# A CIN tower on one core: gathers one group ahead of their products in place of two, half of w1's split moved behind the first products, late weights moved behind the second group's operands

**Profile.** The page is one execution under the profiler, slowest core; times in us unless marked ns, Lnnn a source line. Parts: engine busy times, 40 slices in busy tenths (PEclk is TensorE's granted clock), DMA queues, the critical chain, the costliest instruction groups (busy, mean ns, idle before and its releaser), DMA issues.

```text
span 665.4 us, 11940 instructions
## 1 busy us (share of the span) xinstructions
PE 629.3 (95%) x2825; PEld 497.2 (75%) x2825; DVE 532.4 (80%) x1198; ACT 499.9 (75%) x1601; POOL 497.2 (75%) x463
## 2 busy tenths in 40 slices
PE   0768979999999999999999999999999999999998
PEld 0345758787878878787879878787879788787767
DVE  1772958999895698999896798999895898989950
ACT  3163858888885688888885798888885798888951
POOL 6868898888888898888888888888888869450000
PEclk9996979999999999999999999999999999999999
DMA  7438440321303040312213050402213040000000
GB/s 235 131 86 267 131 116 18 82 53 30 105 10 124 5 129 2 77 56 58 76 11 122 5 129 3 111 21 69 65 27 107 2 129 2 0 1 0 1 0 1
DMA packets 51623, 43.20 MB, mean 65 GB/s; under 512 B 36953, under 2 KB 40588, under 8 KB 51437
## 3 DMA queue, kind: packets, MB, share of 16 engines
q1 hardware_dynamic: 46081, 40.22, 21.3%
q0 software_dynamic: 5120, 1.29, 2.2%
q10 hardware_dynamic: 364, 1.12, 0.5%
HBM read 40.67 MB, written 1.94 MB: 64 GB/s over the span
## 4 chain that ended last, share of the span: by engine, by line
PE 70%; POOL 15%; issue 5%; POOLq 0%; ACT 0%
PE bank L567 17%; PE bank L569 16%; PE bank L568 16%; POOL emb L407 6%; PE g_ps L590 5%; POOL pairs L264 5%; PE g_ps L580 4%; PE x_ps L528 2%; PE x_ps L529 2%; PE x_ps L530 2%; POOL pair_low L447 2%; POOL pair_high L445 2%; PE x_ps L522 1%; PE turn_ps L507 1%; PE bank L627 1%
## 5 line engine op out<-in xcount | busy, mean ns | idle before, releaser
L721 ACT ACTIVATE terms<-bank,x_tokens 128x128 f32<-128x128 f32 x1472 | 459.0, 509 | 114.5 <-PE bank L569 104.8
L567 PE MATMUL bank<-w_high,x_high 128*128 128x512 f32 (+1 forms) x640 | 276.1, 431 | 1.1 <-DVE x_low L858 1.0
L895 DVE SCALAR_TENSOR_TENSOR chain<-bank,x_tokens,chain 128x128 f32<-128x128 f32 x768 | 218.6, 342 | 47.8 <-PE bank L569 46.2
L569 PE MATMUL bank<-w_high,x_low 128*128 128x512 f32 (+1 forms) x640 | 250.3, 391 | 0.0
L568 PE MATMUL bank<-w_low,x_high 128*128 128x512 f32 (+1 forms) x640 | 250.0, 391 | 0.0
L874 DVE TENSOR_REDUCE x<-terms 128x64 f32<-128x1600 f32 x128 | 231.5, 1809 | 0.4
L567 PEld LDWEIGHTS bank<-w_high,x_high 128*128 128x128 f32 x640 | 121.4, 190 | 35.3 <-issue 5.7
L568 PEld LDWEIGHTS bank<-w_low,x_high 128*128 128x128 f32 x640 | 121.6, 190 | 30.3 <-issue 4.1
L569 PEld LDWEIGHTS bank<-w_high,x_low 128*128 128x128 f32 x640 | 121.0, 189 | 25.9
L407 POOL DMA_INDIRECT emb<-in_tables,ids_block x120 | 115.2, 960 | 31.5 <-issue 28.0
L264 POOL TENSOR_TENSOR pairs<-pairs,firsts 117x512 f32<-117x512 f32 x90 | 116.8, 1298 | 5.6 <-DMA fields_twice<-x_scratch 4.4
(11 more groups left out here) (61 smaller groups left out, 344.4 us busy)
## 6 DMA issues: line engine op xcount, KB each, us to landing
pairs<-x_scratch SPq DMA_DIRECT2D x46, 468.0 KB
firsts<-x_scratch SPq DMA_DIRECT2D x16, 234.0 KB
w<-in_w SPq DMA_DIRECT2D x4, 624.0 KB, 6.0
fields_twice<-x_scratch SPq DMA_DIRECT2D x32, 78.0 KB
w<-in_w SPq DMA_DIRECT2D x1, 2496.0 KB, 14.4
pairs<-x_scratch SPq DMA_DIRECT2D x30, 78.0 KB
emb<-in_tables,ids_block POOLq DMA_INDIRECT x120
x_scratch<-emb SPq DMA_DIRECT2D x32, 40.0 KB
```

Source lines behind the costliest of these rows:

```text
L567: nc.tensor.matmul(ps, high, w1_high[:, ws], start=True, stop=False)
L569: nc.tensor.matmul(ps, low, w1_high[:, ws], start=False, stop=True).then_inc(s_y, 1)
L721: ins = nc.scalar.activation(terms[t % 2][:, :, ACT_FIELDS.index(i)], bank[k % RING][:, S * r:S * (r + 1)], ACT.Copy, scale=x0_tokens[t // ...
L895: ins = nc.vector.scalar_tensor_tensor(sums, block_ps, x0_i, b1_row[:, :] if step == 0 else v, ALU.mult, ALU.add)
```

**Starting point.**

| what | before |
|---|---|
| median of three runs | 666.46 us |
| the profiled execution: its own time / its span | 667.2 us / 665.4 us |
| PE busy | 629.3 us (95%), 2825 matmuls |
| DVE, ACT, POOL busy | 532.4, 499.9, 497.2 us |
| longest waits of PE (waits view) | 20.3 us at the start, 7.1 us and 5.1 us for POOL's products and splits |

**Task.**

```python
e = jnp.stack([tbl_0[ids[:, 0]], ..., tbl_38[ids[:, 38]]], axis=1)      # 512 x 39 x 16
x0 = xk = e
for idx, s in enumerate([128, 128, 128]):
    w = weights[idx].reshape(39, fk, s)                                  # fk = 39, 128, 128
    out = jnp.einsum('bid,bjd,ijs->bsd', x0, xk, w) + biases[idx][None, :, None]
    outs.append(out); xk = out
z = jnp.sum(jnp.concatenate(outs[1:], axis=1), axis=-1)
h = jnp.concatenate([z, dense_ctx], axis=1)
h = jnp.maximum(h @ W_top1 + b_top1, 0.0)
h = jnp.maximum(h @ W_top2 + b_top2, 0.0)
y = h @ W_top3
```

**Modification.** Ten early gathers for group 3 are gone; inside the loop, the gathers that stand among the chunks of group g are for group g + 1 in place of g + 2, five behind chunk 0 and five behind chunk 1. In group 1 the last gathers for group 2 stand behind chunk 2 in place of chunk 3, and are four in place of three. VectorE does two of the four parts of w1's split behind the first group's products, and the spread and the split of w0 behind layer 1's first tile. SyncE waits for the last operands of group 1 before it issues w2 and the other late weights.

```diff
@@ SyncE
             bring_group(0, 0)
             bring_group(0, 1)
             sp.wait_ge(s_w1l, SPLITS)
+            sp.wait_ge(s_load[PARTS - 1][1], 16 * LOAD_DMAS[PARTS - 1])
             sp.dma_start(w2[:, :], a["w2"]).then_inc(s_w2, 16)
@@ GpSimd
                 nc.gpsimd.tensor_copy(ids_block[:, 0:groups * GATHERS],
-                                      ids_all[:, bass.ds((n * GROUPS + 4) * GATHERS, groups * GATHERS)])\
+                                      ids_all[:, bass.ds((n * GROUPS + 3) * GATHERS, groups * GATHERS)])\
...
-            early_gathers(2, range(0, 7))
+            early_gathers(2, range(0, 6))
             pool.wait_ge(s_mask, 2 * GROUP_TILES)
             pool.wait_ge(s_prod, CHUNKS)
             for c in range(CHUNKS):
...
-                if c == WHOLE:
-                    early_gathers(2, range(7, GATHERS))
+                if c == WHOLE - 1:
+                    early_gathers(2, range(6, GATHERS))
             spread_rows(0, 1)
-            early_gathers(3, range(GATHERS))
...
-                            if more:
+                            if more or g == 2:
                                 k = (g - 2) * GATHERS + j
-                                gather(g + 2, j, ids_block[:, k:k + 1], s_gather[g % 2])
+                                gather(g + 1, j, ids_block[:, k:k + 1], s_gather[(g + 1) % 2])
...
+                    if g == 2:
+                        lists()
                     for c in range(CHUNKS):
-                        if g == 2 and c == 3 and more:
-                            lists()
                         products(nc.gpsimd, *group_of(n, g), c)
                         if c in SPLIT_CHUNKS:
                             split(*group_of(n, g), c)
-                        gathers({3: range(2), 4: range(2, 5)}.get(c, ()))
+                        gathers({0: range(5), 1: range(5, GATHERS)}.get(c, ()))
                     spread_rows(*group_of(n, g))
-                    gathers(range(5, GATHERS))
@@ TensorE: the wait for w0's low part
+                    pe.wait_ge(s_w0l, 1)
                     pe.wait_ge(s_plow, (q - 1) * len(SPLIT_CHUNKS) + (at + 1))
...
-            pe.wait_ge(s_w0l, 1)
@@ VectorE
-            for c in range(SPLITS):
+            for c in range(SPLITS // 2):
                 split_w1(c)
...
             for c in range(CHUNKS):
                 products(nc.vector, 0, 0, c)
-            dve.wait_ge(s_w0h, 1)
-            nc.vector.tensor_tensor(w0_low[:, :, :], ..., ALU.subtract).then_inc(s_w0l, 1)
+            for c in range(SPLITS // 2, SPLITS):
+                split_w1(c)
+            dve.wait_ge(s_fhigh, 1)
+            x1_columns(0, slice(0, TILE)).then_inc(s_flow, 1)
+            dve.wait_ge(s_x1h, 1)
+            x1_columns(0, slice(TILE, GROUP)).then_inc(s_x1l, 1)
...
+            tile_work(0, 0, True)
 
             dve.wait_ge(s_tokens, 1)
             dve.wait_ge(s_mask, 2 * GROUP_TILES)
             nc.vector.tensor_tensor(spread[0][:, :, 0:FIELDS, :], ..., ALU.mult).then_inc(s_spread, 1)
-            dve.wait_ge(s_fhigh, 1)
-            x1_columns(0, slice(0, TILE)).then_inc(s_flow, 1)
-            dve.wait_ge(s_x1h, 1)
-            x1_columns(0, slice(TILE, GROUP)).then_inc(s_x1l, 1)
...
-            for t in range(2):
-                tile_work(0, t, True)
+            dve.wait_ge(s_w0h, 1)
+            nc.vector.tensor_tensor(w0_low[:, :, :], ..., ALU.subtract).then_inc(s_w0l, 1)
+            tile_work(0, 1, True)
             blocks(dve, body)
```

More of the change, by code:

```diff
@@ L476, in gathers @@
                         for j in js:
-                            if more:
+                            if more or g == 2:
                                 k = (g - 2) * GATHERS + j
-                                gather(g + 2, j, ids_block[:, k:k + 1], s_gather[g % 2])
+                                gather(g + 1, j, ids_block[:, k:k + 1], s_gather[(g + 1) % 2])
                     def lists():
                         for buf in range(2):
-                            pool.wait_ge(s_gather[buf], n * (16 * GATHERS * GROUPS // 2) + 2 * 16 * GATHERS
+                            pool.wait_ge(s_gather[buf], n * (16 * GATHERS * GROUPS // 2) + 16 * GATHERS * (2 - buf)
                                          - (buf == 0) * 16 * WRAP_GATHERS)
-                        take_ids(n, GROUPS)
+                        take_ids(n, GROUPS if more else 1)
                         pool.wait_ge(s_idsb, n + 1)
+                    if g == 2:
+                        lists()
                     for c in range(CHUNKS):
-                        if g == 2 and c == 3 and more:
-                            lists()
                         products(nc.gpsimd, *group_of(n, g), c)
@@ L948, in body @@
                         reduce_piece(n, TILES - 1, piece)
-            for t in range(2):
-                tile_work(0, t, True)
+            tile_work(0, 0, True)
+            dve.wait_ge(s_tokens, 1)
+            dve.wait_ge(s_mask, 2 * GROUP_TILES)
+            nc.vector.tensor_tensor(
+                spread[0][:, :, 0:FIELDS, :],
+                x0_tokens[0][:, :, :, None].to_broadcast([P, GROUP_TILES, FIELDS, TILE_ROWS]),
+                row_mask[:, None, None, :].to_broadcast([P, GROUP_TILES, FIELDS, TILE_ROWS]), ALU.mult)\
+                .then_inc(s_spread, 1)
+            dve.wait_ge(s_w0h, 1)
+            nc.vector.tensor_tensor(w0_low[:, :, :], w0_pair[:, 0:FULL_CHUNKS, :], w0_high[:, :, :],
+                                    ALU.subtract).then_inc(s_w0l, 1)
+            tile_work(0, 1, True)
             blocks(dve, body)
```

**After the run.** About level: a run takes 0.45% less time than it did.

The changed kernel takes 662.23 us (median of 20 runs), the kernel before 665.43 us (20 runs beside them). The ratio is 0.9955, with an interval of 0.9940 to 0.9969: 3.0 us or 0.45% less. The two traces differ by more, 665.4 and 657.8 us of span, since the profiled execution of before (667.2 us) was slower than its median and that of after (659.65 us) was the fastest of its 20. The executions of after spread from 659.65 to 666.12 us, in the main with TensorE's mean granted clock: 659.65 us at 1.000, 660.1 to 661.7 us in the four at 0.997, 660.3 to 663.6 us in the six at 0.995, 661.8 to 664.8 us in the seven at 0.992, 663.46 us at 0.990, 666.12 us at 0.987.

A forecast was written before the change was run, and what follows sets the result against it. TensorE was taken to bound the kernel later on, while in the first block it waits for GpSimd. The sum was 666.46 - 5.5 (earlier at chunk 2) + 0.2 (layer 1's start), rounded to 661.3 us, range 658.0 to 665.2.

The forecast's parts named there:

- Chunk 2 becomes the one that binds: First block, group 2: ten gathers (12.2 us) leave the front of chunk 0 but stand behind chunks 0 and 1, before chunk 2.
- Chunk 2 is ready near 96 us, TensorE took it at 101.5: First block, group 2: TensorE can run at most 5.5 us earlier, about its stall and clock loss of 3.6 + 2.2 us.
- Later groups have the same work, and TensorE sets their pace: Groups behind the first block's early ones: GpSimd's work is unchanged and TensorE paces them; no term in the sum.
- The start of layer 1 is later by 0.2 us: Layer 1's start: two parts of w1's split (2.8 us) replace the spread and w0's split (2.4 us); 0.2 us added.
- The strongest way to the other side: Gathers one group ahead land too late; GpSimd waits about 1 us in 14 groups, clock falls, near 672 us; slower 0.09.

**Why the prediction was right, and what in it was wrong.**

The change makes the kernel 3.0 us faster (662.23 us against 665.43, ratio 0.9955). The prediction said 661.3 us, 5.2 us less, in a range of 658.0 to 665.2. The direction and the place, the first block, were right. Two steps on the way were wrong, a gain counted too small and a loss counted as nothing. They partly cancel, so that the forecast lies within 1 us of the time is in part luck.

**The main cause.** In the first block GpSimd's work (the products of each group, in seven chunks, and the gathers between them) paces TensorE, and both halves of the change let GpSimd deliver earlier. Measured at the first matmul of layer 2 (205.7 us before, 195.8 us after), GpSimd's order of gathers alone gives 5.6 us (200.1 us) and VectorE's order alone 4.3 us (201.4 us), each in one trace, together the 9.9 us of the whole. Then a part is given back that only the new order of gathers brings: the loads of the next group now run while ScalarE and VectorE pass from the first round of the loop to the second. The block that follows took 151.1, 151.3 and 152.8 us in three traces in place of 148.7. With these loads cut to a few columns it took 148.7 us again, and the kernel 657.0 us, 4.3 us less than the change. With the same loads of the kernel before held back until they ran across the passages, two of its blocks took 0.8 and 1.4 us more. So the medians weigh the halves otherwise than layer 2 does: VectorE's order alone took 2.6 us off, GpSimd's order alone 0.9 us, both 3.6 us in the same series.

**"Chunk 2 becomes the one that binds": right.** It was argued that the ten gathers in front of chunk 0 of group 2 would only move to in front of its chunk 2. In the trace after, TensorE's stall moved from chunk 0 (3.61 us, ended 88.8 us) to chunk 2 (2.99 us, ended 92.6 us).

**"Chunk 2 is ready near 96 us, TensorE took it at 101.5": wrong in size, and the first step that failed.** It was ready at 92.5 us and had been taken at 103.4, so the room was 10.8 us, not the 5.5 that the prediction called the most TensorE could gain. The larger part is the start of group 1. The prediction counted 2.8 us for the shorter first gather and let the moved half of w1's split take back one or two. The gather did shorten by 2.74 us (6.24 to 3.50), but nothing was taken back: group 1's ten gathers ended at 33.5 us, before the moved half (33.2 to 36.0 us) could hold one, while before, a second gather had been held for 2.53 us by the spread and w0's split, which are gone from there too. So they ended 4.9 us earlier, and the products of group 1 began 5.3 us earlier (51.5 to 46.2). The smaller part is the clock: before, TensorE ran at 0.50 (1.2 GHz) behind its stall at 85 us and reached chunk 2 1.9 us later than the 14 banks at GpSimd's pace that the prediction counted.

**"Later groups have the same work, and TensorE sets their pace": wrong, the second step that failed.** The work is the same, but the loads that follow the gathers moved in time. In the changed kernel they were issued at 204.6 to 210.0 us, and the passage into the second round came at 211 to 215 us; before, they were issued at 200 to 206 us and the passage came at 222. That is where 2.4 us in one trace and 4.1 us in another went, a term that the prediction put at nothing. At the second passage GpSimd was further ahead, the loads were through before it, and nothing was lost. With GpSimd's order alone it was 4.6 us, which is why that half shows only 0.9 us in the median although it is 5.6 us ahead at layer 2.

**"The start of layer 1 is later by 0.2 us": not resolved.** Its first matmul began at 36.52 us in place of 36.02, but at 37.65 us in a second trace of the changed kernel. The difference hid behind the stalls that follow.

**The strongest way to the other side did not happen.** One group of lead suffices: behind group 1, GpSimd waited for operands once in the first block, for 1.1 us, up to 69.9 us. The 672 us given for this path follow from no sum: 14 waits of 1 us on top of 661.3 us would make 675.

**The late weights** were rightly given nothing: without SyncE's wait in front of them the kernel took 662.1 us, and 661.8 us with it.

**What the traces and the medians say together.** The traces differ by 7.6 us, the medians by 3.2. Part is that the trace before was an execution 1.8 us slower than its median. The second trace of the changed kernel fits: 9.9 us gained, 4.1 lost and these 1.8 off leave 4.0 us, where its series measured 3.6. The rest is the changed kernel's spread, 659.65 us at a mean clock of 1.000 to 666.12 us at 0.987; in the second trace of it the clock was 0.61 and 0.54 in the two windows of 2 us right behind the passage. That its other executions lose their clock at the same place was not traced.

**What hangs on luck in the kernel before.** With GpSimd's and VectorE's order as before, and only one group's loads per round of the loop held back, one traced execution had its first gather of group 1 done in 1.58 us beside the full split, began group 1's products at 43.5 us and took 661.2 us, where ten others took 664.5 to 670.5. The kernel before has such times too, 661.6 us once in 20 and 660.9 to 662.1 us in three of 13 beside that run, but none of these was traced. So halving the split also shortens a delay that the old kernel paid in two of the three traces with the full split and, by the times, in most executions, not in all.

**What to carry to other kernels.**

When work is moved out from in front of one deadline, compute the time at the next deadline behind its new place: the gain is the room there. When the engine that paces a stretch also issues transfers, its new schedule moves those transfers, so look at what they will run across; a loop's passage from one round to the next is such a place, and the first things to read are the "issue" gap of each engine there, the DMA share, and when the transfers of kind "instruction" come. A descriptor-issuing engine beside long operations of VectorE should be read instruction by instruction, since one held issue shifts every later one. And a gain seen at one place of a trace should be followed to the end: 5.6 us at layer 2 left 0.9 us in the median.

**What the runs showed of the hardware.**

- A passage between rounds of a loop cost ScalarE a gap of 1.6 to 1.7 us in which it waited for nothing that the profile shows, and 2.8 to 5.1 us where group loads ran across its start at a DMA share of 0.5 to 0.86 (six such gaps in five traces). The share of the loads in it is shown by taking them away (1.65 us) and by putting them there (2.8 and 3.4 us). The Trainium skill, page "Runtime: NRT & Kernel Launch", section "Instruction fetch mechanics", states that a taken branch whose target is outside the window forces a DMA fetch before execution goes on. The traces agree as far as they go: at five passages without loads the first two transfers of kind "instruction" came 0.6 to 0.7 us before and 0.2 us behind the start of ScalarE's last copy, at six with loads 0.0 to 1.8 us and 1.0 to 3.5 us behind it, and ScalarE went on 1.8 to 2.2 us behind one of the two in all eleven. Which engine each transfer is for stands in no row, so that ScalarE waits for its own is argued, not shown.
- An indirect gather of GpSimd, 0.94 us alone, took 6.24 us and 3.50 us when issued beside four and two back-to-back splits of VectorE, and ended 0.85 us behind the last of them in both. The Trainium skill, page "SBUF — State Buffer", section "A bandwidth-pool intuition that's wrong (but worth ruling out)", states of a transfer issued by GpSimd beside a `tensor_copy` of VectorE that it is blocked until VectorE's end and about 115 ns more. The operation here is another, a `tensor_tensor`; the trace agrees that there is a wait, but it lasted over several operations in a row and ended 0.85 us behind the last. The same gather took 1.58 us within the same 5.55 us of splits in one execution, where it began 0.72 us behind their start in place of 0.15; what decides between the two stays open.
- TensorE's granted clock fell to 0.50 (1.2 GHz) after a stall of 7.1 us and after one of 3.6 us in the kernel before, and in the changed kernel's first trace stayed at 1.00 (2.4 GHz) after one of 3.0 us. In its second trace it stayed at 1.00 after one of 2.1 us in the first block, and fell (0.61 and 0.54 in windows of 2 us) behind one of 2.4 us at the passage.
